# Layer norm of a mixture of experts on turned rows inside the tile loop, and output rows stored per tile

**Profile.** How to read it: one execution, slowest core, us unless ns; L and a number is a source line. 1 busy time by engine, 2 the same in 40 slices (tenths; PEclk the granted TensorE clock), 3 DMA queues, 4 the chain that set the end, 5 groups by cost and what they waited for, 6 DMA issues and landing times. The chain is left out here.

```text
span 3263.9 us, 86845 instructions
## 1 busy us (share of the span) xinstructions
PE 3048.2 (93%) x29020; PEld 2370.3 (73%) x29020; DVE 2505.7 (77%) x5782; ACT 2268.4 (70%) x6848; POOL 1947.9 (60%) x3091
## 2 busy tenths in 40 slices
PE   5569999999999999999999999999998999848998
PEld 3448888888888888888888888888774444545444
DVE  5669999999999999999999999999654443664443
ACT  4768888888888888888888888888543333323333
POOL 1588888888888888888888888888710000000000
PEclk8779999999999999999999999999998999959999
DMA  4456776767777767777677767767432322002323
GB/s 100 122 146 169 190 187 170 178 170 179 182 185 178 173 177 178 174 184 182 176 176 175 179 172 187 183 168 177 122 95 84 137 106 103 5 4 76 146 98 123
DMA packets 587924, 482.94 MB, mean 148 GB/s; under 512 B 464492, under 2 KB 504076, under 8 KB 581340
## 3 DMA queue, kind: packets, MB, share of 16 engines
q1 hardware_dynamic: 587484, 477.39, 55.1%
HBM read 285.39 MB, written 191.86 MB: 146 GB/s over the span
## 5 line engine op out<-in xcount | busy, mean ns | idle before, releaser
L1058 DVE SCALAR_TENSOR_TENSOR conv_k<-PP,tk,conv_k 128x256 f32<-128x256 f32 x1536 | 722.6, 479 | 61.0 <-ACT conv_k L893 33.5
L831 POOL TENSOR_TENSOR X<-X,tmp 96x31 f32<-96x31 f32 (+15 forms) x992 | 534.5, 539 | 77.8
L1058 DVE SCALAR_TENSOR_TENSOR conv_v<-PP,tv,conv_v 128x256 f32<-128x256 f32 x1152 | 539.0, 477 | 45.0 <-ACT conv_v L893 35.4
L828 POOL TENSOR_TENSOR tmp<-At,X 96x31 f32<-96x31 f32 (+15 forms) x992 | 486.3, 490 | 63.2 <-DMA At<-n_d 5.0
L1227 PE MATMUL PP<-xn,wk 128*128 128x268 f32 x1024 | 342.2, 418 | 35.9 <-DVE conv_k L1058 27.9
L814 POOL TENSOR_TENSOR rk<-ss,half 96x8 f32<-96x8 f32 x128 | 209.1, 1633 | 175.1 <-DVE ss L1026 175.1
L796 POOL TENSOR_TENSOR Sg<-S,gend 128x512 f32<-128x512 f32 x256 | 266.0, 1039 | 62.0 <-DVE S L1017 62.0
L865 ACT ACTIVATE recA<-TG,es 96x128 f32<-96x128 f32 x1024 | 285.1, 369 | 5.3 <-DVE es L1051 5.3
L893 ACT ACTIVATE conv_k<-PP,tk 128x256 f32<-128x256 f32 x512 | 245.4, 481 | 54.9 <-PE PP L1227 47.6
L1191 PE MATMUL RB<-rhs,Yf 96*96 96x128 f32 x2048 | 269.0, 274 | 14.6 <-DVE rhs L1006 14.5
L857 ACT ACTIVATE recA<-TG 128x128 f32<-128x128 f32 x1024 | 265.5, 272 | 24.6 <-PE TG L1278 24.6
(11 more groups left out here) (280 smaller groups left out, 6751.2 us busy)
## 6 DMA issues: line engine op xcount, KB each, us to landing
kqg_d<-kqgA SPq DMA_DIRECT2D x128, 512.0 KB, 6.3
kqgB<-kqg_d SPq DMA_DIRECT2D x128, 512.0 KB, 4.4
rec_d<-recA SPq DMA_DIRECT2D x128, 480.0 KB, 3.4
recB<-rec_d SPq DMA_DIRECT2D x128, 480.0 KB, 5.8
f1gates<-f1gates_d SPq DMA_DIRECT2D x24, 1024.0 KB, 6.8
f2gates<-f2gates_d SPq DMA_DIRECT2D x24, 1024.0 KB, 6.8
gdec<-gdec_d SPq DMA_DIRECT2D x128, 128.0 KB, 5.6
apk_d<-apkA SPq DMA_DIRECT2D x128, 128.0 KB, 3.3
```

The costliest lines, as they stand in the source:

```text
L828: nc.gpsimd.tensor_tensor(t, At[q % 2][:, j, j + 1:].unsqueeze(2).broadcast_to(sh), X[q % 2][:, j, 0:cols].unsqueeze(1).broadcast_to(sh), ...
L831: nc.gpsimd.tensor_tensor(x, x, t, ALU.subtract).then_inc(sub_ev, 1)
L1058: return nc.vector.scalar_tensor_tensor(acc, src[:, :, j:j + SPAN], w[:, j:j + 1], acc, ALU.mult, ALU.add)
```

**Old kernel.**

- median of 3 runs: 3266.42 us (3254.58 to 3269.03)
- profiled execution, its own time: 3265.66 us
- span of the profile: 3263.9 us
- mean granted clock of TensorE: 0.963 of full speed
- busy: PE 93%, DVE 77%, ACT 70%, POOL 60%
- landing of one group of `gates` (1,024 KB): median 6.8 us from its issue

**Computes.**

```
x = x + delta_attention(layernorm(x))    # 8 heads, 3 sub-steps per token
x = x + mixture(layernorm(x))            # "f1" in the kernel
x = x + decay_attention(layernorm(x))
x = x + mixture(layernorm(x))            # "f2" in the kernel, the same weights

def mixture(xt):                         # 4,096 tokens, D = H = 128, E = 15
    shared = relu(xt @ sW1 + sb1) @ sW2 + sb2
    probs  = softmax(xt @ router_W + router_b)
    top_p, top_i = top_k(probs, 3)       # cw: top_p at top_i, 0 elsewhere
    h  = relu(xt @ eW1[e] + eb1[e])      # all 15 experts, dense
    ye = h @ eW2[e] + eb2[e]
    return shared + sum_e cw[:, e] * ye
```

**Modification.** The change replaces the layer norm loop of both mixtures. Tile n + 2 is now normalised inside the body of tile n: its xT is turned into rows (tokens on partitions) in one new bank, `pr`; DVE sums and centres, ACT squares each row block with a running sum, POOL takes the power -0.5, DVE scales, and the rows are turned back and copied to `xn`. Ahead of the loop only tiles 0 and 1 are done. The router's logits come out directly as rows, four products per tile, with the bias added by DVE; the turning product is gone. `ph` has three banks instead of four. In the second mixture each finished tile n - 1 is turned, copied and stored during tile n, by the queue that also issues the `gates` transfers, and `store_rows` is removed. Router operations move by one expert where `r_sub` and `r_exp` stand.

```diff
@@ -1371,10 +1337,9 @@
                 sr(r, 1)
 
 
-def normed_mixture(nc, g, tag):
+def normed_mixture(nc, g, tag, last=False):
 
...
@@ -1385,12 +1350,12 @@
         per_e = lambda n: [sem(f"{n}{e}") for e in range(NE)]
         w1, w2 = sb("w1", [128, NE, 128]), sb("w2", [128, NE, 128])
         b1, b2 = sb("b1", [128, NE]), sb("b2", [NE, 128])
-        rw, rb = sb("rw", [128, NE]), sb("rb", [NE, 1])
-        xc = sb("xc", [128, 4, TILE])
-        sq = sb("sq", [128, 2, TILE])
-        rs = sb("rs", [128, 4, QUARTER])
-        eps = sb("eps", [128, 1])
-        lt = sb("lt", [NE, TILE])
+        rw, rb = sb("rw", [128, E_N]), sb("rb", [128, E_N])
+        rows = sb("rows", [128, 2, 4, 128])
+        sq = sb("sq", [128, 4, 128])
...
@@ -1401,15 +1366,17 @@
         gates = [sb(f"gates{i}", [128, E_N, TILE]) for i in range(2)]
         hr, hs = sb("hr", [128, DEEP, TILE]), sb("hs", [128, DEEP, TILE])
         gates_d = nc.dram_tensor(tag + "gates_d", (2, E_N, TILE), F32, kind="Internal").ap()
-        ph = [pb(f"ph{i}") for i in range(DEEP)]
+        WIDE = 3
+        ph = [pb(f"ph{i}") for i in range(WIDE)]
         py = [pb(f"py{i}") for i in range(2)]
-        pl, pt = pb("pl"), pb("pt")
-        cen, var, rep = ph[0:2], ph[2:4], py
-        centred, squared, copied, varied, rooted, inverted, spread, scaled, eps_ready = (
-            sem(n) for n in ("centred", "squared", "copied", "varied", "rooted", "inverted", "spread", "scaled", "eps_ready"))
+        pl, pt, pr = pb("pl"), pb("pt"), pb("pr")
+        turn_bank = lambda n: (py[1] if n == 1 else pr)[:, :].rearrange("p (a d) -> p a d", a=4)
+        rows_mm, sum_ev, mean_ev, cent_ev, sq_ev, ve_ev, rs_ev, hat_ev, hat_mm, xn_ev, mhalf_ev = (
+            sem(n) for n in ("rows_mm", "row_sum", "row_mean", "centred", "squared", "var_eps", "root", "normed", "hat_mm", "xn_ready", "mhalf"))
+        st_mm, st_ev, stored = sem("store_mm"), sem("store_rows"), [sem(f"stored{i}") for i in range(2)]
         h_mm, relu, hs_ev, y_mm = (per_e(n) for n in ("h_mm", "relu", "scaled_h", "y_mm"))
-        lt_mm, lt_ev, tr_mm, mx_ev, sub_ev, exp_ev, den_ev, rden_ev, p_ev, top_ev, topf_ev, m_ev, cw_ev, ct_mm, ct_ev, acc_ev = (
-            sem(n) for n in ("lt_mm", "lt_ready", "tr_mm", "max_ready", "sub_ready", "exp_ready", "den_ready", "rden_ready", "p_ready",
+        lg_mm, bias_ev, mx_ev, sub_ev, exp_ev, den_ev, rden_ev, p_ev, top_ev, topf_ev, m_ev, cw_ev, ct_mm, ct_ev, acc_ev = (
+            sem(n) for n in ("logit_mm", "biased", "max_ready", "sub_ready", "exp_ready", "den_ready", "rden_ready", "p_ready",
                              "top_ready", "top3_ready", "match_ready", "cw_ready", "ct_mm", "cwt_ready", "acc_ready"))
         zeroed, router_in, w1_in, w2_in, gates_out = (sem(n) for n in ("zeroed", "router_in", "w1_in", "w2_in", "gates_out"))
@@ -1418,11 +1385,15 @@
         x_of = lambda i: g.xT[:, i // 2, TILE * (i % 2):TILE * (i % 2 + 1)]
         xn_of = lambda i: g.xn[:, i // 2, PAD + TILE * (i % 2):PAD + TILE * (i % 2 + 1)]
 
+        def out_rows(sp, n):
+            sp.wait_ge(st_ev, n + 1)
+            dst = d["out"].rearrange("b t d -> (b t) d")[TILE * n:TILE * (n + 1), :].rearrange("(a p) d -> p a d", p=128)
+            sp.dma_start(dst, xo[:, n % 2, :, :]).then_inc(stored[n % 2], 16)
...
@@ -1438,80 +1409,79 @@
                 need(sp, hs_ev[E_N - 1], n - 2)
                 for k, (a, b) in enumerate(GROUPS):
                     sp.dma_start(gates[n % 2][:, a:b, :], gates_d[n % 2, a:b].partition_broadcast(128)).then_inc(gates_in[n % 2][k], 16)
+                if last and n:
+                    out_rows(sp, n - 1)
+            if last:
+                out_rows(sp, NT - 1)
+                for i in range(2):
+                    sp.wait_ge(stored[i], 16 * (NT // 2))
...
 
         @block.tensor
         def _(pe):
             mm = nc.tensor.matmul
 
...
+            def rows_of(n):
+                if n >= NT:
+                    return
+                if n > 1:
+                    pe.wait_ge(xn_ev, n)
+                for a in range(4):
+                    end = nc.tensor.transpose(turn_bank(n)[:, a, :], x_of(n)[:, a * 128:(a + 1) * 128], g.ident[:, :])
+                end.then_inc(rows_mm, 1)
+
+            def hat(n):
+                if n >= NT:
+                    return
+                pe.wait_ge(hat_ev, n + 1)
+                for a in range(4):
+                    end = nc.tensor.transpose(turn_bank(n)[:, a, :], rows[:, n % 2, a, :], g.ident[:, :])
+                end.then_inc(hat_mm, 1)
+
+            def r_lg(n):
                 if n == 0:
                     pe.wait_ge(router_in, 32)
...
+                pe.wait_ge(xn_ev, n + 1)
+                need(pe, bias_ev, n - 1)
                 for a in range(4):
-                    last = mm(pt[:, a * NE:(a + 1) * NE], lt[:, a * 128:(a + 1) * 128], g.ident[0:NE, 0:NE], start=True, stop=True)
-                last.then_inc(tr_mm, 1)
+                    end = mm(pt[:, a * NE:a * NE + E_N], xn_of(n)[:, a * 128:(a + 1) * 128], rw[:, :], start=True, stop=True)
+                end.then_inc(lg_mm, 1)
+
+            def store_turn(n):
+                pe.wait_ge(acc_ev, n + 1)
+                pe.wait_ge(xn_ev, min(n + 3, NT))
+                need(pe, st_ev, n - 1)
+                for a in range(4):
+                    end = nc.tensor.transpose(turn_bank(0)[:, a, :], x_of(n)[:, a * 128:(a + 1) * 128], g.ident[:, :])
+                end.then_inc(st_mm, 1)
 
             def r_ct(n):
                 pe.wait_ge(cw_ev, n + 1)
+                need(pe, ct_ev, n - 1)
                 for a in range(4):
-                    last = nc.tensor.transpose(pl[0:NE, a * 128:(a + 1) * 128], cw[:, a, :], g.ident[:, :])
-                last.then_inc(ct_mm, 1)
+                    end = nc.tensor.transpose(pl[0:NE, a * 128:(a + 1) * 128], cw[:, a, :], g.ident[:, :])
+                end.then_inc(ct_mm, 1)
 
             def hidden(n, e):
                 n, e = n + e // NE, e % NE
                 if n == NT:
                     return
-                if e >= DEEP:
-                    pe.wait_ge(relu[e - DEEP], n + 1)
+                if e == 0:
+                    pe.wait_ge(xn_ev, n + 1)
+                if e >= WIDE:
+                    pe.wait_ge(relu[e - WIDE], n + 1)
                 else:
...
+                    need(pe, relu[NE + e - WIDE], n - 1)
+                mm(ph[(n * NE + e) % WIDE][:, :], w1[:, e, :], xn_of(n), start=True, stop=True).then_inc(h_mm[e], 1)
+
+            rows_of(0)
+            rows_of(1)
+            hat(0)
+            r_lg(0)
+            hat(1)
             pe.wait_ge(w1_in, 64)
             hidden(0, 0)
             hidden(0, 1)
+            r_ct(0)
             pe.wait_ge(w2_in, 64)
             for n in range(NT):
                 pe.wait_ge(ct_ev, n + 1)
@@ -1521,49 +1491,52 @@
                     hidden(n, e + 2)
                     pe.wait_ge(hs_ev[e], n + 1)
                     mm(py[n % 2][:, :], w2[:, e, :], hs[:, e % DEEP, :], start=False, stop=e == NE - 1).then_inc(y_mm[e], 1)
+                    if e == 1:
+                        rows_of(n + 2)
+                    if e == 11:
+                        hat(n + 2)
                     if n + 1 < NT:
                         if e == 0:
-                            r_lt(n + 1)
-                        if e == 2:
-                            r_tr(n + 1)
+                            r_lg(n + 1)
                         if e == 7:
                             r_ct(n + 1)
+                    if last and n and e == 14:
+                        store_turn(n - 1)
+            if last:
+                store_turn(NT - 1)
 
         @block.scalar
         def _(act):
...
+            def square(n):
+                if n >= NT:
+                    return
+                act.wait_ge(cent_ev, n + 1)
+                need(act, sq_ev, n - 1)
+                for a in range(4):
+                    end = nc.scalar.activation(sq[:, a, :], rows[:, n % 2, a, :], ACT.Square, accum_out=var[:, n % 2, a:a + 1])
+                end.then_inc(sq_ev, 1)
+
+            def keep_xn(n):
+                if n >= NT:
+                    return
+                act.wait_ge(hat_mm, n + 1)
+                nc.scalar.activation(xn_of(n).rearrange("p (a d) -> p a d", a=4), turn_bank(n), ACT.Copy).then_inc(xn_ev, 1)
+
+            def keep_out(n):
+                act.wait_ge(st_mm, n + 1)
+                if n >= 2:
+                    act.wait_ge(stored[n % 2], 16 * (n // 2))
+                nc.scalar.activation(xo[:, n % 2, :, :], turn_bank(0), ACT.Copy).then_inc(st_ev, 1)
 
             def r_exp(n):
                 act.wait_ge(sub_ev, n + 1)
                 nc.scalar.activation(lg[:, :, 0:E_N], lg[:, :, 0:E_N], ACT.Exp).then_inc(exp_ev, 1)
 
...
+            square(0)
+            square(1)
+            keep_xn(0)
+            keep_xn(1)
+            r_exp(0)
             act.wait_ge(w1_in, 64)
             for n in range(NT):
```

(177 more changed lines are left out.)

**Forecast.** TensorE was taken to bound the mixtures inside their tiles, chains the openings. The terms -28 - 5 + 7 + 35 + 10 were summed to +19 us, from 3266 to about 3283 us, range 3262 to 3302.

**After the run.** Run time went up by 0.68%.

The changed kernel takes 3287.89 us (median of 6 runs, 3280.03 to 3290.01) against 3266.74 us for the kernel before in the same comparison (6 runs): a ratio of 1.0068, 95% interval 1.0056 to 1.0079. It is slower by 21 us. Its profile spans 3286.7 us against 3263.9 us.

The account below looks back on a forecast made before the run.

Parts of the forecast that it names:

- two gains and one larger loss: Gains: openings 28 us, end 5 us; loss: late gates in the second mixture, 35 us idle plus 10 us half clock.
- The direction: Whole kernel: slower, 3266 to about 3283 us; chances 0.09 faster, 0.41 the same, 0.50 slower.
- the mechanism: Second mixture: SyncE waits for tile n - 1's rows before fetching gates(n + 1), needed at once, so tiles 2 to 7 lose time.
- The openings: Start of each mixture: cut to tiles 0 and 1, about 22 instead of 36.2 us; 14 us saved each, 28 in all.
- the tail: End of the kernel: the store stage becomes one tile's turn, copy and store; 5 us saved.
- The bodies: Inside the mixtures: 5 us added over 16 tiles with the store's turning, and 2 us for DVE; 7 us more.
- The 2 us set aside for DVE: Inside the bodies: 2 us added because DVE has centring and top 3 back to back.
- The idle stretch: Second mixture, before tiles 2 to 7: 8 us from copy to gated tile, a third covered; 6 us lost each, 35 us.
- The half clock: After the gaps before tiles 2 to 7: up to 2 us more each time, 10 us in all.
- The other outcome named: Second mixture: the wait is mostly covered and the clock doesn't fall, 3250 us; chance of faster 0.09.

**Why the prediction was right, and which terms were mis-sized.**

The changed kernel was forecast 17 us slower, at 3283 us (3262 to 3302), by two gains and one larger loss. Its terms add up to 19 us, which gives 3285 and not 3283 us. It took 3287.89 us against 3266.74. The direction and the mechanism held; the sizes of three terms did not, and that the total came so close was in part luck, as told below.

**The main cause.** SyncE, one queue in program order, fetches the gates (the experts' weights for each token) and stores the output rows. In the second mixture it issued the gates of tile n, then waited for the output rows of tile n - 1, which are ready only at the end of tile n. The gates of tile n + 1 stood behind that wait, although they were needed at once; SyncE waited 252.7 us for the rows in all. Six tiles lost 52.2 us by it in the profile: the body of the second mixture, from the first to the last multiplication by a gate, took 297.2 us, and 245.0 us with the same store issued behind the next gates and nothing else changed. With that one move the kernel took 3228.11 us, 0.9904 of the kernel before; with such a wait alone added to the kernel before it took 3300.56 us, 1.0116 of it.

**The openings** were forecast to shrink by 14 us in each mixture, as only tiles 0 and 1 are normalised ahead of the loop. The opening runs from a mixture's first product to its first multiplication by a gate. The second went from 36.2 to 22.3 us, the first from 38.1 (2480.07 to 2518.2) to 23.8 us (2483.6 to 2507.4). Right, as was the tail: 5 us forecast, 6.3 measured.

**The bodies** were forecast to take 7 us more over both mixtures, for the added work. This term was wrong in sign: without the store they got shorter by 2.8 us in the first mixture and 2.1 in the second, and the store's turnings added 2.6. What made them shorter wasn't tried. The 2 us set aside for DVE, whose centring and top 3 stand back to back, weren't seen: the bodies of the changed kernel's first mixture, which have both, were the 2.8 us shorter. The chain of small DVE and ACT operations fitted in the slack of a loop bound by TensorE, in both mixtures. With the layer norm and router changes but the old store stage, the kernel took 3233.73 us, 0.9913 of the kernel before.

**The idle stretch** of TensorE ahead of each late tile was sized at 6 us a tile, 35 us in all; it was 28.4 us, 4.7 a tile. From the copied rows to the first gated tile 7.3 us passed (3043.18 to 3050.50), 8 had been counted.

**The half clock** behind each idle stretch was the most mis-sized step: up to 2 us each time, 10 us in all. The store order cost 52.2 us, of which 28.4 were idle, so 23.8 are left for it. The stretches at a granted clock of 0.50 add up to 46.9 us over the six tiles (3.7 to 9.1 us each), and half of that is 23.4. The 2 us had been read off one pair of passes in the opening, not off the whole stretch at half clock. With unused products in the idle stretch the gates came as late, the clock stayed at 1.00 and the kernel took 3259.73 us, 0.9991 of the kernel before: the clock lost 22.6 us beside the 29.6 us of the wait itself. Idle and clock errors had opposite signs, 45 us forecast against 52.2. The other outcome named, that the wait is mostly covered and the clock doesn't fall (3250 us), didn't come.

The Trainium skill, page "TensorE: Matmul & The Clock Gate", section "HAM oscillation — how this bites in real kernels", tells of a loop whose every turn waits for a DMA and starts again at the lower clock, so that the transition is paid at each turn. By that the price comes once per late tile, and the trace agrees: the clock stood at 0.50 behind each of the six late tiles' waits, 23.8 us in all.

**The total.** The loss by the store order came 7 us larger than forecast, and 7.4 us more appeared in parts that the change doesn't touch (the next paragraph). Against them stood the bodies, 9 us better than forecast (2.3 us shorter where 7 more had been counted), and the tail, 1.3 us better. That these errors nearly cancelled is luck. The direction isn't: the wait that the forecast had named as the loss is the one that the runs measured.

**Where the sum doesn't close.** The spans differ by 22.8 us: -14.3 and -13.9 for the openings, -2.8 and +52.7 for the bodies, -6.3 for the tail leave 7.4 us. 7.0 of them lie in the two attentions, which the change doesn't touch: the first ends 3.5 us later (2481.47 + 0.42 against 2477.97 + 0.42), and the stretch between the last gated tile of the first mixture and the first product with the decay attention's state is 3.5 us longer (178.9 against 175.4 us). That stretch took 176.6, 175.7 and 178.5 us in the three experiments built on the changed kernel: with the store moved behind the next gates, with the old store stage, and with the unused products. Likewise the spans of the changed kernel and of the one with the store moved differ by 61.2 us and their second bodies by 52.2; 7.1 us of the rest stand ahead of the first mixture's first gated tile (2507.4 against 2500.3), where both run the same code. In the changed kernel the weight loads of TensorE stood more there for nothing that the profile shows, 45.5 us in 19 stretches against 38.6 in 17 before:

```profile
PEld b_pair L1808 <- issue: 45.5, 19, 2.7
...
PEld b_pair L1796 <- issue: 38.6, 17, 3.4
```

Why it moves wasn't tried.

**What to carry to other kernels.**

An engine that issues DMAs is a queue in program order: before a store is added to it, ask what stands behind the store's wait, and when that is needed (here the gates of the next tile, six times). Put the store behind the loads for the next turn: here SyncE then still waited 85.3 us for the output rows, but nothing was needed behind these waits. Price an idle stretch of TensorE as the wait and the half clock behind it, read over the whole stretch until the granted clock is back; here the second was about three quarters of the first (22.6 against 29.6 us). Work may move into a loop bound by TensorE at no cost while its chain on the other engines stays inside their slack, as in the first mixture here (242.0 us after, 244.8 before).

**What the runs showed of the hardware.**

- In the changed kernel the granted clock stood at 0.50 for 7.7 us after TensorE had been idle for 4.87 us, and for 3.7 to 9.1 us over the six late tiles. In the kernel before with the wait added it stood at 0.50 for at least 5.0 us in each late tile, after idle stretches of 2.87 to 4.07 us. With the same wait filled by products (at most 0.70 us idle left) it stayed at 1.00 in all six. The Trainium skill, page "TensorE: Matmul & The Clock Gate", section "What's actually happening", says that the throttled state is the default and activity releases it; unused products held the full clock here as well as useful ones.
- When four groups of gates were fetched in a row, DVE could use the first (1,024 KB) 4.8 us after its issue (3045.73 to 3050.50), in the opening 4.3 us (2975.36 to 2979.64). The small write to DRAM ahead of it, issued right behind a 256 KB store of output rows, took 2.1 us until the gates followed (3043.64 to 3045.73), and 1.6 us where the store came later (3022.29 to 3023.85).
- The power of a 128x4 tile took POOL 1.01 us (2961.42 in the changed kernel), where 128x2 had taken 0.70 us.
